# Token maxima of the last layer's hidden activations: taken block by block inside the convolution stage

### What is the reference?

```python
def act_quant(x):
    scale = 127.0 / jnp.clip(jnp.max(jnp.abs(x), axis=-1, keepdims=True), 1e-05)
    return jnp.clip(jnp.round(x * scale), -128, 127) / scale
...
h = bit_linear(x, w1)                        # x and the weights quantised
h = depthwise_conv1d(h.transpose(0, 2, 1), conv_w, conv_b)   # 3 taps along the tokens
h = h.transpose(0, 2, 1)
h = jax.nn.silu(h)
return bit_linear(h, w2)                     # act_quant(h): a maximum per token over 1024 channels
```

### What was edited?

TensorE transposes one channel block of all eight token tiles as soon as it has gone through silu, in the loop over the blocks and two blocks behind the first product. VectorE takes each block's 8 maxima per partition (one per token tile) after the outer taps of a block two further on, and forms one maximum over the 8 blocks at the end. The first product of a batch waits for its two token halves one by one.

```diff
-        am2, s2, os2 = sb("am2", [P, BT]), sb("s2", [P, BT]), sb("os2", [P, BT])
+        amh, am2, s2, os2 = sb("amh", [P, BT, NHC]), sb("am2", [P, BT]), sb("s2", [P, BT]), sb("os2", [P, BT])
...
+                    def first_product(b, h):
+                        for n in range(G):
+                            if h == 0:
+                                pe.wait_ge(sm["xq_low"][n], b + 1)
+                            for k in range(KC):
+                                for i, x in enumerate(XQ[n]):
+                                    last = nc.tensor.matmul(SC[h % 2][:, n * TOK:(n + 1) * TOK], w1q[:, k, h * P:(h + 1) * P], x[:, k, :],
+                                                            start=k == 0 and i == 0, stop=k == KC - 1 and i == 1)
+                        last.then_inc(sm["h_psum"][h % 2], 1)
+
+                    def turn(b, h):
+                        n = b * HALF + h // 2
+                        pe.wait_ge(sm["s_ready"][h % 2], n + 1)
+                        if n:
+                            pe.wait_ge(sm["tile_taken"][h % 2], n)
+                        for tile in range(BT):
+                            last = nc.tensor.transpose(GP[h % 2][:, tile * P:(tile + 1) * P], SL[:, h, tile * P:(tile + 1) * P], ident[:, :])
+                        last.then_inc(sm["tile_psum"][h % 2], 1)
...
                             pe.wait_ge(sm["y_taken"][g], b + 1)
-                            pe.wait_ge(sm["xq_low"][g], b + 1)
-                        for h in range(NHC):
+                        for h in range(NHC + 2):
                             if h >= 2:
                                 pe.wait_ge(sm["z_ready"][h % 2], b * HALF + h // 2)
-                            for n in range(G):
...
-                            last.then_inc(sm["h_psum"][h % 2], 1)
-                        for g in range(G):
-                            for t in range(TT):
-                                tile = g * TT + t
...
-                                for h in range(NHC):
-                                    if tile == 0:
-                                        pe.wait_ge(sm["s_ready"][h % 2], b * HALF + h // 2 + 1)
-                                    last = nc.tensor.transpose(GP[tile % 2][:, h * P:(h + 1) * P], SL[:, h, tile * P:(tile + 1) * P], ident[:, :])
-                                last.then_inc(sm["tile_psum"][tile % 2], 1)
+                            if h < NHC:
+                                first_product(b, h)
+                            if h >= 2:
+                                turn(b, h - 2)
...
-                        for h in range(NHC):
-                            z, y = Z[h % 2], SC[h % 2]
...
+                        for h in range(NHC + 2):
+                            if h < NHC:
+                                z, y = Z[h % 2], SC[h % 2]
+                                dve.wait_ge(sm["z0_ready"][h % 2], b * HALF + h // 2 + 1)
+                                link(stt(z[:, 1:S], y[:, 0:S - 1], cwc[:, h, 0:1], z[:, 1:S], ALU.mult, ALU.add))
+                                stt(z[:, 0:S - 1], y[:, 1:S], cwc[:, h, 2:3], z[:, 0:S - 1], ALU.mult, ALU.add).then_inc(sm["z_ready"][h % 2], 1)
+                            if h >= 2:
+                                i = h - 2
+                                dve.wait_ge(sm["tile_psum"][i % 2], b * HALF + i // 2 + 1)
+                                nc.vector.tensor_reduce(amh[:, :, i], GP[i % 2][:, :].rearrange("p (t n) -> p t n", n=P), AX, ALU.max,
+                                                        apply_absolute_value=True).then_inc(sm["tile_taken"][i % 2], 1)
+                        for i in range(2):
+                            dve.wait_ge(sm["tile_taken"][i], (b + 1) * HALF)
                         for g in range(G):
                             s = slice(g * TT, (g + 1) * TT)
-                            for t in range(TT):
...
+                            link(nc.vector.reduce_max(am2[:, s], amh[:, s, :], AX))
                             link(tsc(am2[:, s], am2[:, s], 1e-5, None, ALU.max))
```

More of the change, by code:

```diff
@@ L2588, in _ @@
                             pe.wait_ge(sm["y_taken"][g], b + 1)
-                            pe.wait_ge(sm["xq_low"][g], b + 1)
-                        for h in range(NHC):
+                        for h in range(NHC + 2):
                             if h >= 2:
                                 pe.wait_ge(sm["z_ready"][h % 2], b * HALF + h // 2)
-                            for n in range(G):
[L2595 to L2598, removed]
-                            last.then_inc(sm["h_psum"][h % 2], 1)
-                        for g in range(G):
-                            for t in range(TT):
-                                tile = g * TT + t
-                                n = b * (BT // 2) + tile // 2
-                                if n:
-                                    pe.wait_ge(sm["tile_taken"][tile % 2], n)
-                                for h in range(NHC):
-                                    if tile == 0:
-                                        pe.wait_ge(sm["s_ready"][h % 2], b * HALF + h // 2 + 1)
-                                    last = nc.tensor.transpose(GP[tile % 2][:, h * P:(h + 1) * P], SL[:, h, tile * P:(tile + 1) * P], ident[:, :])
-                                last.then_inc(sm["tile_psum"][tile % 2], 1)
+                            if h < NHC:
+                                first_product(b, h)
+                            if h >= 2:
+                                turn(b, h - 2)
                         for g in range(G):
@@ L2729, in _ @@
                             tt(lo, GP[g][:, :], hi.bitcast(f32), ALU.subtract).then_inc(sm["xq_low"][g], 1)
-                        for h in range(NHC):
-                            z, y = Z[h % 2], SC[h % 2]
-                            dve.wait_ge(sm["z0_ready"][h % 2], b * HALF + h // 2 + 1)
-                            link(stt(z[:, 1:S], y[:, 0:S - 1], cwc[:, h, 0:1], z[:, 1:S], ALU.mult, ALU.add))
-                            stt(z[:, 0:S - 1], y[:, 1:S], cwc[:, h, 2:3], z[:, 0:S - 1], ALU.mult, ALU.add).then_inc(sm["z_ready"][h % 2], 1)
+                        for h in range(NHC + 2):
[9 more added lines that the diff above has]
+                                                        apply_absolute_value=True).then_inc(sm["tile_taken"][i % 2], 1)
@@ L2744, in _ @@
-                            for i in range(2):
-                                dve.wait_ge(sm["tile_taken"][i], b * (BT // 2) + (g + 1) * TT // 2)
+                            link(nc.vector.reduce_max(am2[:, s], amh[:, s, :], AX))
                             link(tsc(am2[:, s], am2[:, s], 1e-5, None, ALU.max))
```

### Where does the old version spend its time?

One profiled execution on the slowest core, in us unless ns is written; L12 is line 12 of the kernel. 1 busy time (PEld: TensorE's weight loads), 2 busy tenths in 40 slices (PEclk: granted clock), 3 DMA queues, 4 the chain that ended last, 5 costly groups with the idle time before them and its releaser, 6 DMA issues. The chain is left out here.

```text
span 2936.2 us, 43492 instructions
## 1 busy us (share of the span) xinstructions
PE 2408.5 (82%) x16502; PEld 1972.3 (67%) x16502; DVE 1946.4 (66%) x4381; ACT 1507.4 (51%) x2566; POOL 804.0 (27%) x703
## 2 busy tenths in 40 slices
PE   4778888876689999999859999999999376768665
PEld 3545555544478888888749999999999255545444
DVE  4688878875556666666646666656665468687867
ACT  2456667753446665565425454444543255545443
POOL 2233434432322443444430000000000572626030
PEclk9789989887799999999979999999999698889888
DMA  7500000000100111100032343333441511211000
GB/s 233 215 1 17 16 1 16 8 8 10 43 1 1 46 37 37 35 21 14 20 115 88 127 140 129 119 119 124 136 136 58 168 49 35 64 33 58 1 15 15
DMA packets 152616, 184.22 MB, mean 63 GB/s; under 512 B 21560, under 2 KB 118101, under 8 KB 152408
## 3 DMA queue, kind: packets, MB, share of 16 engines
q1 hardware_dynamic: 139400, 154.16, 16.0%
q0 software_dynamic: 12288, 27.15, 2.9%
q10 hardware_dynamic: 720, 0.12, 0.0%
HBM read 116.38 MB, written 71.43 MB: 64 GB/s over the span
## 5 line engine op out<-in xcount | busy, mean ns | idle before, releaser
L2400 POOL DMA_INDIRECT picked<-expert_out,so x128 | 126.6, 989 | 862.9 <-DMA so<-slots 762.9
L161 PE MATMUL SC<-Xhi,Whi 128*128 128x320 f32 x1024 | 320.0, 313 | 4.3 <-DVE Xlo L2197 2.5
L161 PE MATMUL SC<-Xlo,Whi 128*128 128x320 f32 x1024 | 317.2, 310 | 0.0
L161 PE MATMUL SC<-Xhi,Wlo 128*128 128x320 f32 x1024 | 317.1, 310 | 0.0
L638 POOL TENSOR_TENSOR PR<-PR,rs 128x616 f32<-128x616 f32 x128 | 157.6, 1231 | 398.8 <-DVE rs L1021 398.6
L1405 POOL TENSOR_TENSOR ff_Hlo<-ff_HF,ff_Hhi 128x512 fp32r<-128x512 f32 x108 | 142.9, 1323 | 388.6 <-ACT ff_Hhi L1538 388.5
L2168 ACT ACTIVATE Hhi<-HF 128x320 fp32r<-128x320 f32 x256 | 120.7, 472 | 154.8 <-DVE HF L2223 154.8
L161 PEld LDWEIGHTS SC<-Xhi,Whi 128*128 128x128 f32 x1024 | 193.1, 189 | 4.9 <-issue 2.8
L2211 DVE TENSOR_TENSOR Hlo<-HF,Hhi 128x320 fp32r<-128x320 f32 x256 | 125.5, 490 | 104.3 <-ACT Hhi L2168 104.3
L161 PEld LDWEIGHTS SC<-Xlo,Whi 128*128 128x128 f32 x1024 | 193.2, 189 | 0.0
L161 PEld LDWEIGHTS SC<-Xhi,Wlo 128*128 128x128 f32 x1024 | 192.9, 188 | 0.0
(11 more groups left out here) (489 smaller groups left out, 6962.8 us busy)
## 6 DMA issues: line engine op xcount, KB each, us to landing
expert_in<-zeros SPq DMA_DIRECT2D x4, 5120.0 KB, 32.6
rowsin<-expert_in SPq DMA_DIRECT2D x32, 640.0 KB, 6.0
expert_out<-rowsout SPq DMA_DIRECT2D x32, 640.0 KB, 4.0
first_expert<-L_wg SPq DMA_DIRECT2D x16, 512.0 KB, 6.7
first_expert<-L_wu SPq DMA_DIRECT2D x16, 512.0 KB, 6.8
first_expert<-L_wd SPq DMA_DIRECT2D x16, 512.0 KB, 7.6
Wraw<-L_wg SPq DMA_DIRECT2D x16, 512.0 KB, 6.8
Wraw<-L_wu SPq DMA_DIRECT2D x16, 512.0 KB, 7.1
```

The lines of the kernel that those rows point to most:

```text
L161: last = nc.tensor.matmul(out, lhs[l], rhs[r], start=start and n == 0, stop=stop and n == 2)
L2400: nc.gpsimd.indirect_dma_start(picked[g][:, t, k, :], None, oute[:, :], bass.IndirectOffsetOnAxis(ap=so[g][:, t, k:k + 1], axis=0)).then_i ...
```

### What were the times without the change?

| | |
|---|---|
| median of 3 runs | 2937.88 us (2935.78 to 2942.83) |
| the profiled execution | 2937.98 us, span 2936.2 us |
| VectorE busy, whole span | 1946.4 us (66%) |
| TensorE matmul busy, whole span | 2408.5 us (82%) |
| ScalarE busy, whole span | 1507.4 us (51%) |
| batch 0, 2439.0 to 2481.4: TensorE / VectorE / ScalarE busy | 29.48 / 31.32 / 23.60 us of 42.40 |
| granted TensorE clock in that stretch | 0.89 of full speed |

### Did it help?

The edit saved 0.78% of the run time.

The changed kernel takes 2915.41 us (2914.43 to 2917.09, 4 runs) where the kernel before took 2938.46 us (4 runs): 0.9922 of the time, 95% interval 0.991 to 0.9934, some 23 us less. Its profiled execution has a span of 2912.7 us; TensorE's and VectorE's work is almost what it was.

A forecast was written before the change was run, and what follows sets the result against it. The convolution loop was taken as bounded by a ring of waits, not one engine; some 3.7 us less per batch in loop and maxima plus about 1.5 us earlier start gave 4 x 5 = 20 us: 2918 us, range 2910 to 2932.

The forecast's parts named there:

- earlier start: Start of each batch: first products wait for one half of the low parts only, so about 1.5 us earlier.
- ring of waits: Convolution loop before: product waits for taps two blocks before; 5.93 us and some 0.1 us of gaps for two blocks.
- VectorE's own work: Changed convolution loop: about 2.5 + 1.2 = 3.7 us per block on VectorE, without waiting for the ring.
- the loss of 1 us at the third block: Convolution loop: 1 us lost at the third block, on top of about 30 us for eight blocks.
- First tap to multiplication: Each batch, VectorE's first tap to first multiplication with the scales: 33.5 us in place of 37.3.
- the last block's transposes hide behind two earlier maxima: End of the loop: TensorE's last transposes run beside two maxima of 1.19 us each, adding no time.
- The scale's small operations and its spreading: Behind the loop: maximum over blocks and small operations about 0.9 us, spreading exposed for the first half about 1.5 us.
- The feared way: TensorE at half clock in the denser loop: about 5.5 us a block for 3.7, time about 2974 us.
- loop term: First tap to first multiplication, with maxima moved into the loop: some 3.7 us less per batch.
- start term: Ahead of the first tap: each batch starts about 1.5 us earlier.

### Why was the prediction right, and where its sizes were off?

The forecast was 2918 us (2910 to 2932) by 20 us saved in four batches; measured were 2915.41 us and 23 us.

**Main cause.** VectorE's maxima, eight of 1.22 us a batch, moved into a loop in which VectorE had waited three times a batch, 0.93 to 1.07 us each (once a batch after the change), and after which the transposes and maxima had a stage of their own. With that alone, without the earlier start, the kernel took 2923.83 us, 13.3 us less than before. The same block-wise transposes and maxima behind the loop took 2937.87 us, no less than before (ratio 1.0004, 0.9993 to 1.0014). So it is the place of the transposes and maxima, not their form.

**The loop would go over from a ring of waits (product, middle tap, two outer taps, and only then the product two blocks on) to VectorE's own work: right.** The forecast was 3.7 us a block; the changed kernel's chain of waits shows 3.64. The product (2.13 us) and the middle tap (1.22 us) fit beside it, as reckoned, and the loss of 1 us at the third block is there with 0.93 to 0.95 us. The Trainium skill's page "VectorE: DVE Perf Modes", section "The TRN2 errata", counts 120 cycles and one per element at 0.96 GHz for a source in PSUM, by which a maximum over 1024 elements is an estimated 1.19 us. The trace agrees with 1.22 us for one, 1.13 us from start to start behind the taps; eight results in place of one cost nothing.

**First tap to multiplication, 33.5 us forecast: 34.04 to 34.18 measured.** This is the term that was mis-sized. The step "the last block's transposes hide behind two earlier maxima" failed: VectorE waited 0.99 us for them in three batches and 0.87 us in the last. The chain of waits of the changed kernel, batch 0, shows why two were not to be had:

```profile
2467.83 1.14 DVE amh L2744
2468.98 0.14 issue
2469.11 1.95 PE GP L2562 x8
```

The transposes write the PSUM tile from which VectorE takes the maximum of the block two before, so they began only behind that maximum, and one maximum was left beside them, 1.13 us from start to start. Besides, TensorE had stood idle for 2.58 us, and they ran at half clock, 1.94 us for eight. Busy time and granted clock of TensorE in stretches of the changed kernel (us, busy, instructions, clock as a share of 2.4 GHz, so that 0.50 is 1.2 GHz, DMA share, GB/s):

```profile
2435.90:2439.50 3.60, 3.54 (x8) 0.50 0.00 0
2439.50:2465.40 25.90, 19.80 (x105) 1.00 0.21 61
2465.40:2469.10 3.70, 1.06 (x8) 0.72 0.25 73
2469.10:2475.00 5.90, 3.65 (x16) 0.50 0.16 44
...
2482.00:2486.00 4.00, 3.67 (x32) 1.00 0.00 0
```

With 20 idle-filling transposes behind each of the last two blocks' transposes, the last eight took 1.07 us, which fits beside one maximum; the wait was gone, and the stretch took 32.82 us. The scale's small operations and its spreading, 2.4 us in the sum, took 2.8 us from the end of the last maximum, with VectorE waiting 0.80 us for TensorE and ScalarE; with the gaps filled they took 2.4 us and that wait was 0.34 us. So the saving per batch was 2.9 to 3.7 us (37.0 to 37.8 before), not 3.7 throughout; in four batches 12.6 us for 14.8.

**The earlier start, 1.5 us a batch forecast: 1.4 to 2.0 measured**, 6.8 us in all. The second low part came 1.71 us behind the first in three batches of the kernel before and 1.90 us in the last. Letting the first products start early, with nothing else changed, made the kernel 8.5 us faster (2928.62 us): these 6.8 us and the 2.4 us that come next, less 0.5 us in the loop.

**What the sum left out.** The stretches between the convolution stages became 2.4 us shorter, in the changed kernel and with the early start alone. The difference lies in the next batch's attention, where TensorE forms the second product (the one with the second weights) of the last batch in two halves, with attention scores ahead of and behind the second half. TensorE's timeline of the kernel before: the first half, the next scores, the second half, the scores behind it:

```profile
2488.37 5.33 PE L2542 MATMUL GP<-w2q,SQ 128*128 128x256 bf16 x32 [2.09 <-DVE SQ L2757]
2496.71 0.70 PE L177 MATMUL SC<-maskb,identb 128*128 128x308 bf16 x2 [3.01 <-DVE L3PR L244]
...
2500.64 4.66 PE L2542 MATMUL GP<-w2q,SQ 128*128 128x256 bf16 x32
2505.14 0.43 PE L177 MATMUL SC<-maskb,identb 128*128 128x308 bf16 x2
```

The same in the changed kernel:

```profile
2482.08 3.67 PE L2542 MATMUL GP<-w2q,SQ 128*128 128x256 bf16 x32 [1.56 <-DVE SQ L2762]
2490.43 0.45 PE L177 MATMUL SC<-maskb,identb 128*128 128x308 bf16 x2 [4.67 <-DVE L3PR L244]
...
2494.02 3.80 PE L2542 MATMUL GP<-w2q,SQ 128*128 128x256 bf16 x32
2497.66 0.43 PE L177 MATMUL SC<-maskb,identb 128*128 128x308 bf16 x2
```

The first half's 5.33 us in place of 3.67 cost nothing: behind it TensorE waited for VectorE (3.01 and 4.67 us), and the next scores began 15.28 and 15.29 us after the first multiplication. From there to the last row the granted clock was 0.64 before and 0.76 after, and the last row began 23.71 and 22.52 us after the multiplication: 1.19 of the 1.22 us by which the stretch from batch 0 to batch 1 became shorter (102.23 to 101.01 us). In the three stretches of all six kernels what follows that row is the same within 0.2 us. With the maxima in the loop but without the early start, the first half took 3.67 us every time, and two of the three stretches were still 0.8 and 1.0 us longer than in the changed kernel, with 4.26 and 4.47 us for the second half. With TensorE's gaps filled, the second half took 4.61 to 4.79 us, and the three stretches together were 3.2 us longer than in the changed kernel: most of the 5.3 us won by the filling went there. What decides where the half clock falls was not tested; only its place and price are read from the rows.

**The feared way did not come.** Half of TensorE's clock throughout the denser loop was to cost 14 us a batch. The granted clock there was 1.00 (2439.50 to 2465.40), with TensorE busy 19.80 of 25.90 us; the low clock lay at the loop's start (0.50 from 2435.90 to 2439.50) and behind the loop, where TensorE waited.

The forecast of 20 us in four batches came out as 12.6 + 6.8 + 2.4 us by the trace and as 23 us by the medians: a loop term too large by about 2 us, a start term somewhat small, and a term missing. That the total came so near is in part luck, as these errors go against each other.

### What carries over to other kernels?

Where a loop is bounded by a ring of waits through several engines, work that an engine does behind the loop can be moved into its wait, and the price is the engine's own sum per turn; here 3.64 us a block in the loop replaced 3.03 us and a stage of maxima. Work out the last turn by itself: what was hidden in the loop has less to hide behind there, and TensorE may come to it after a pause and at half clock. Look for waits on "all parts" that guard an operation which uses them one after the other: taking one apart was worth 8.5 of the 23 us here, 6.8 of them by the earlier start itself, and added no work.

### What did the runs show of the hardware?

With TensorE's pauses behind the loop filled by transposes that nobody reads, its clock stayed up there, and the half clock came later. Busy time and granted clock of TensorE in stretches of the filled kernel (columns as above):

```profile
2468.80:2475.70 6.90, 6.47 (x56) 1.00 0.23 67
...
2484.00:2489.50 5.50, 5.28 (x32) 0.69 0.00 0
```

From 2468.8 to 2475.7 us TensorE ran nothing but 128x128 float32 transposes, and the clock stayed at 1.00. In the changed kernel the clock in that part was 0.50, and the first half of the second product behind it ran at 1.00; in the filled one the fall met that half (0.69, 5.28 us for 3.67). The Trainium skill's page "TensorE: Matmul & The Clock Gate", section "Part 1: The HAM clock gate", has the half rate as the idle state, which activity releases; the rows agree, with 0.50 behind the idle 2.58 us. The same page of the Trainium skill says in its section "Part 4: PE-mode transpose" that the full clock does not engage in transpose mode. Here the measurement differs: these transposes, which the trace lists as matmuls with the identity, held 1.00, eight of them in 1.07 us against 1.94 us at 0.50. In the changed kernel the clock even rose under them: from 2473.28 to 2478.1 us TensorE ran nothing but transposes (those of the scale and of the next batch's normalised rows), and the granted clock was 0.50 from 2476.20 to 2477.20 and 0.97 from 2477.20 to 2478.20. Whether the trace's form is the page's transpose mode, no run here shows.
